# Relative values of cross attention kept with the query last, and the clearing of a buffer in channel attention moved behind a wait

### What is the reference?

```python
# cross attention: H = 16 heads of D = 64, TEXT = 77 keys, MAXREL = 16
sim = jnp.einsum('bihd,bjhd->bhij', q, k) * SCALE
dist = jnp.clip(jnp.arange(TEXT)[None, :] - jnp.arange(nq)[:, None], -MAXREL, MAXREL) + MAXREL
sim = sim + jnp.einsum('bihd,ijd->bhij', q, rel_k[dist]) * SCALE
attn = jax.nn.softmax(sim, axis=-1)
out = jnp.einsum('bhij,bjhd->bihd', attn, v)
out = out + jnp.einsum('bhij,ijd->bihd', attn, rel_v[dist])
...
return out.reshape(b, nq, INNER) @ Wo + bo

# channel attention: 16 heads of 8, on the layer norm of x
q = (x @ Wq + bq).reshape(b, h, dh, t)
k = (x @ Wk + bk).reshape(b, h, dh, t)
v = (x @ Wv + bv).reshape(b, h, dh, t)
attn = jax.nn.softmax(jnp.einsum('bhdt,bhds->bhts', k, v) * temperature, axis=-1)
out = jnp.einsum('bhdt,bhts->bhds', q, attn)
```

### What does the change do?

The SBUF buffer behind `near` is used through a second view, `rv_rows`, for the relative values: the query is now the innermost index, where it was the outermost. Both copies out of PSUM write through that view (runs of eight neighbours, or four in the last group), and the projection reads 92 neighbours for each batch where it read elements that lie 64 apart. The earlier uses of `near` are as before. In channel attention GpSimd waits until `xn_t` is complete before it clears `q_heads`.

```diff
@@ -731,6 +731,7 @@
         xn_t = sb("xn_t", [P, TOK])
         near = sb("near", [P, NEAR, BP])
         near_flat = near[:].rearrange("p i a -> p (i a)")
+        rv_rows = near_flat.rearrange("p (a i) -> p a i", i=NEAR)
         rel = sb("rel", [TEXT, B * H, NEAR])
         rel_b = sb("rel_b", [TEXT, 2, H, NEAR])
         ctx_in = sb("ctx_in", [P, 2, D])
@@ -981,7 +982,7 @@
             for i in range(0, NEAR, 16):
                 k = min(8, NEAR - i)
                 act.wait_ge(rv_done, i // 8 + 1)
-                nc.scalar.activation(near[:, i:i + k, :], pj[0].rearrange("p (i a) -> p i a", a=BP)[:, 0:k, :], ACT.Copy)\
+                nc.scalar.activation(rv_rows[:, :, i:i + k], pj[0].rearrange("p (i a) -> p a i", a=BP)[:, :, 0:k], ACT.Copy)\
                     .then_inc(rv_copied[0], 1)
             act.wait_ge(yt_done, 1)
             nc.scalar.activation(y_t[0], pj[0][:, 0:4 * NEAR].rearrange("p (b i) -> p b i", b=4), ACT.Copy)\
@@ -1096,7 +1097,7 @@
             for i in range(8, NEAR, 16):
                 k = min(8, NEAR - i)
                 dve.wait_ge(rv_done, i // 8 + 1)
-                nc.vector.tensor_copy(near[:, i:i + k, :], pj[1].rearrange("p (i a) -> p i a", a=BP)[:, 0:k, :])\
+                nc.vector.tensor_copy(rv_rows[:, :, i:i + k], pj[1].rearrange("p (i a) -> p a i", a=BP)[:, :, 0:k])\
                     .then_inc(rv_copied[1], 1)
             dve.wait_ge(yt_done, 2)
             nc.vector.tensor_copy(y_t[1], pj[1][:, 0:4 * NEAR].rearrange("p (b i) -> p b i", b=4)).then_inc(yt_ready[1], 1)
@@ -1283,7 +1284,7 @@
             for c in range(2):
                 for pair in range(PAIRS):
                     ins = nc.tensor.matmul(pj[c][:, 0:4 * NEAR], w_o[:, pair, :],
-                                           near[:].rearrange("p i (b a) -> p b a i", a=PAIRS)[:, 4 * c:4 * c + 4, pair, :],
+                                           rv_rows.rearrange("p (b a) i -> p b a i", a=PAIRS)[:, 4 * c:4 * c + 4, pair, :],
                                            start=(pair == 0), stop=(pair == PAIRS - 1))
                 ins.then_inc(yt_done, 1)
             for t in range(TILES):
@@ -1745,6 +1746,7 @@
         @block.gpsimd
         def _(pool):
             norm_rsqrt(nc, pool, norm)
+            pool.wait_ge(xnt_ready, 4)
             nc.gpsimd.memset(q_heads[:], 0.0).then_inc(q_zeroed, 1)
             pool.wait_ge(loaded, 16 * len(LOADS))
             nc.gpsimd.tensor_tensor(temp[:], temp[:], head_mask[:], ALU.mult).then_inc(temp_ready, 1)
```

### Where does the old version spend its time?

The page is one execution under the profiler, slowest core; times in us unless marked ns, Lnnn a source line. Parts: engine busy times, 40 slices in busy tenths (PEclk is TensorE's granted clock), DMA queues, the critical chain, the costliest instruction groups (busy, mean ns, idle before and its releaser), DMA issues. The chain is left out here.

```text
span 1997.6 us, 34811 instructions
## 1 busy us (share of the span) xinstructions
PE 1706.2 (85%) x9248; PEld 1279.8 (64%) x9248; DVE 1403.3 (70%) x2540; ACT 1268.1 (63%) x3944; POOL 1100.2 (55%) x1108
## 2 busy tenths in 40 slices
PE   5699999989999996899999999988888399997824
PEld 2465565555556554688888888854777278886623
DVE  6899989999999997366666666624222566665377
ACT  4689989989998995377777777622222245555223
POOL 1289979988998995065555556615344243131014
PEclk9599999999999998999999999988999699999965
DMA  1123323332332233100000001021444200001000
GB/s 40 48 97 102 101 87 102 101 97 97 100 104 90 100 104 123 47 4 8 9 8 8 7 5 37 2 73 65 130 152 160 58 1 1 0 0 47 0 18 21
DMA packets 65604, 117.81 MB, mean 59 GB/s; under 512 B 9315, under 2 KB 25835, under 8 KB 65115
## 3 DMA queue, kind: packets, MB, share of 16 engines
q1 hardware_dynamic: 59896, 94.24, 14.8%
q0 software_dynamic: 5600, 22.30, 3.3%
HBM read 108.27 MB, written 11.15 MB: 60 GB/s over the span
## 5 line engine op out<-in xcount | busy, mean ns | idle before, releaser
L288 POOL TENSOR_TENSOR m_work<-m_du,m_b_rows 128x1024 f32<-128x1024 f32 x256 | 605.1, 2364 | 142.8 <-DVE m_work L511 69.6
L511 DVE TENSOR_TENSOR_SCAN m_work<-m_banks,m_work 128x1024 f32<-128x1024 f32 x256 | 583.1, 2278 | 3.2 <-ACT m_banks L374 2.8
L374 ACT ACTIVATE m_banks<-m_delta,m_a_neg 128x510 f32<-128x510 f32 x512 | 332.6, 683 | 33.1 <-DVE m_work L511 2.8
L616 PE MATMUL m_banks<-m_ident,m_work 128*128 128x128 f32 x2048 | 276.4, 279 | 70.7 <-DVE m_y_last L502 51.0
L616 PEld LDWEIGHTS m_banks<-m_ident,m_work 128*128 128x128 f32 x2048 | 224.5, 143 | 159.8 <-DVE m_work L511 112.1
L963 ACT ACTIVATE c_e_b<-c_banks,c_nmax 128x77 f32<-128x77 f32 (+2 forms) x768 | 242.9, 341 | 74.1 <-DVE c_nmax L1066 73.2
L625 PE MATMUL m_banks<-m_hc,m_ident 128*128 128x512 f32 x512 | 263.3, 596 | 0.4
L875 POOL TENSOR_TENSOR c_e_b<-c_e_b,c_z_inv 128x154 f32<-128x154 f32 (+2 forms) x384 | 169.5, 470 | 161.7 <-DVE c_z_inv L1075 159.6
L388 ACT ACTIVATE m_hc<-m_banks,m_c_cols 128x256 f32<-128x256 f32 x512 | 213.0, 468 | 1.3 <-PE m_banks L616 1.1
L1780 ACT ACTIVATE h_e_b<-h_banks,h_nmax 128x256 f32<-128x256 f32 x256 | 118.9, 469 | 106.2 <-PE h_banks L1854 98.8
L626 PEld LDWEIGHTS m_banks<-m_hc,m_ident 128*128 128x128 f32 x512 | 97.6, 191 | 122.9 <-issue 122.9
(11 more groups left out here) (392 smaller groups left out, 2927.2 us busy)
## 6 DMA issues: line engine op xcount, KB each, us to landing
m_b_rows<-m_b_scratch SPq DMA_DIRECT2D x256, 256.0 KB, 3.1
c_weights<-in_c_weights SPq DMA_DIRECT2D x1, 3072.0 KB, 12.3
e_x_sorted<-in_e_fill SPq DMA_DIRECT2D x1, 2838.0 KB
e_rows<-e_x_sorted SPq DMA_DIRECT2D x22, 129.0 KB, 2.2
e_y_back<-e_y_pairs SPq DMA_DIRECT2D x8, 256.0 KB, 4.1
c_weights<-in_c_band SPq DMA_DIRECT2D x1, 1771.0 KB
c_v_b<-c_v_ap_scratch SPq DMA_DIRECT2D x8, 140.0 KB
x_res<-in_x SPq DMA_DIRECT2D x1, 1024.0 KB, 5.4
```

What stands on the lines that cost most here:

```text
L288: nc.gpsimd.tensor_tensor(bx[slot % 2].rearrange("p (k n) -> p k n", k=CT), du[:, :, cols], over_k(b_rows[:, slot, :]), ALU.mult).then_inc ...
L374: ins = nc.scalar.activation(time(decay[slot % 2])[:, 2 * k:2 * k + 2, 1:], time(delta[:, k, cols])[:, :, 1:], ACT.Exp, scale=a_neg[:, k, ...
L511: nc.vector.tensor_tensor_scan(state[slot], decay[slot], bx[slot], 0.0, ALU.mult, ALU.add)\
L616: ins = nc.tensor.transpose(turned_block(i)[:, k * P:(k + 1) * P], state[slot % 2][:, k * QUARTER + i * P:k * QUARTER + (i + 1) * P], iden ...
```

### What were the times without the change?

| What | Before |
|---|---|
| median of 3 runs | 2002.53 us (2002.44 to 2002.82) |
| the profiled execution's own time | 1999.36 us |
| its span | 1997.6 us |
| busy: TensorE, weight loads | 1706.2 us, 1279.8 us |
| busy: VectorE, ScalarE, GpSimd | 1403.3 us, 1268.1 us, 1100.2 us |
| mean granted clock of TensorE | 0.938 of full speed |

### What happened to the run time?

Change in run time: -0.42%.

The kernel after took 1991.62 us (median of 5 runs, 1990.51 to 1996.54), the kernel before 2002.47 us beside it. The ratio is 0.9958 with a 95% interval of [0.9945, 0.9972]: faster by 8.4 us, between 5.6 and 11.0, some 0.4%. (The two medians lie 10.85 us apart; the ratio of the runs, which is not that of their medians, gives the smaller 8.4.) The profiled execution took 1991.37 us with a span of 1989.6 us, where before it was 1997.6.

What follows compares the result with a forecast made beforehand. TensorE was taken to bound the tail of cross attention. Savings of nearer 8.0 us there and 2.9 us in channel attention sum to 10.9: 2002.5 - 10.9 = 1991.6 us, range 1989.0 to 1995.5.

Steps and rivals of the forecast that it cites:

- The stride, and not the clock, sets the pace of the strided projection: Last projection of cross attention: its stride of 64 elements, not the clock, makes a pass take about 0.62 us.
- The clock starts low, so 8.0 us are saved and not 10: Same projection: half speed for some seven passes, about 3.9 us, then 8.7 for 25; 7.4 us saved, nearer 8.0.
- the full clock: Same projection: TensorE granted full clock throughout would save some 2 us more than counted.
- The copies that write short runs cost nothing: Copies before the projection: ScalarE idled 3.25 us before a copy of 0.60, so only the last could show.
- The clear behind the last copy gives 2.9 us: Channel attention: moving GpSimd's 3.51 us clear away from the last four normalizations, 4.00 us instead of 1.11, saves 2.9 us.
- The rival, that the clear then delays the staging of the values: Channel attention: staging loses what VectorE gains; with slow passes and transposes, about 2004.5 us; chance of slower 0.02.
- The sum of 10.9 us reaches the end: Whole kernel: both savings lie on the path through the barriers between stages, so 2002.5 - 10.9 = 1991.6 us.

### Why was the prediction right?

The main cause of the gain is the read of the moving operand: with the query innermost, TensorE reads neighbours in SBUF, and the 32 passes of the last projection of cross attention fell from 20.08 to 10.13 us. With that view alone the kernel was 9.4 us faster (6.4 to 12.4). The whole change measured 8.4 us (5.6 to 11.0), against 10.9 forecast. That the median of 1991.62 us lies on the forecast 1991.6 is in part luck: single executions of the kernel after took from 1982.97 to 1999.36 us, and two errors of the sum cancel, as told below.

- *The stride, and not the clock, sets the pace of the strided projection.* Right, and the reason is now narrower. It took 20.08 us when the clock began at 0.56 and 20.06 us when it was 1.00 from the start. At full clock a pass of 368 columns takes 0.31 us for neighbours, 0.32 for pairs of neighbours, 0.33 at a stride of two elements, and 0.65, 0.65 and 0.62 us at strides of 4, 63 and 64 elements. In these layouts a pass is fast where at least every second column lies 4 or 8 bytes behind the one before it, and slow where all lie 16 bytes or more apart. The Trainium skill, in "Advanced Engine Details and Errata", section "SBUF Cachelines", says that SBUF has 16-byte lines and that at least two hits on a line are needed to absorb the latency of the memory; the traces here agree, with 0.33 us at a stride of 8 bytes against 0.65 at 16. No run tried a stride of 12 bytes. That nothing else runs beside the projection is not quite so: ScalarE copies its first bank meanwhile, 0.48 us, which holds nothing up.
- *The clock starts low, so 8.0 us are saved and not 10.* This is the term that was mis-sized. I took the granted clock of 0.56 over the first 3.90 us as part of the program. It is not: in the profile after, the clock was 1.00 from the first pass and 9.95 us were saved; in a second profile of the same kernel it began at 0.56, the projection took 11.83 us, and 8.2 us were saved. The prediction named the full clock as a case worth some 2 us more, and that is the case that the first profile shows.
- *The copies that write short runs cost nothing.* Right: the copy of a full bank took 597 ns on ScalarE and 691 ns on VectorE, before and after.
- *The clear behind the last copy gives 2.9 us.* Right: the last four normalizations went from 4.00 to 1.11 us, and with the clear moved alone the first query projection came 12.31 us after the start of its stage instead of 15.2; the kernel was 2.8 us faster (0 to 5.6, so that the rows carry this more than the time does). A single normalization had stood still for nearly the whole clear, 3.43 us where the median is 0.34. The Trainium skill, in "SBUF — State Buffer", section "Who interferes with whom", says that VectorE in its two-port modes and GpSimd exclude each other for a whole instruction; this row agrees with it. No run shows in which mode the normalization ran.
- *The rival, that the clear then delays the staging of the values.* It didn't: GpSimd idled 3.98 us between the clear, with the small product behind it, and the first staging copy.
- *The sum of 10.9 us reaches the end.* The time came out, but not by these terms alone. The traces show 9.95 + 2.89 = 12.8 us in the two changed places, and a span that is 8.0 us shorter. In the same pair of profiles the stage of the experts, which isn't changed, took 244.1 us where it took 239.2. My low size for the projection and this loss pull against each other. The stage varies by itself, 244.1 and 251.4 us in two profiles of the kernel after and 239.2 and 242.5 in two of the kernel before, most of it in its loop over the expert groups; in the longest, TensorE's granted clock in that loop was 0.94 instead of 0.99. What comes first there, the low clock or the longer loop, stays open. Whether the stage's earlier start also makes it longer stays open too: three profiles with the fast projection lie at 243.6 us and above, three without at 242.5 and below, and that is too few to tell.

### What carries over to other kernels?

Lay out the moving operand of an fp32 matmul so that columns come at least in pairs of neighbours or at a stride of two elements; whole rows of neighbours aren't needed. The sign to look for is a pass that takes twice as long as one with as many columns that reads neighbours, both at full clock. Let a long clear on GpSimd run where VectorE waits for somebody else, not beside its short copies and scalings. Compare the lengths of stages and not only the ends: a stage that varies by itself can hide or feign some microseconds.

### What did the runs show of the hardware?

- At half clock the strided read costs next to nothing: a pass took 0.62 us at stride 64 under a granted 0.56 and 0.61 us for pairs of neighbours under 0.50. Here the layout pays only where TensorE is granted its full 2.4 GHz.
- The same program was granted different clocks at the same place in different executions: the kernel before began its strided projection at 0.56 in one profile and at 1.00 in the other, the kernel after its read of neighbours at 1.00 and at 0.56.
- A stride of two elements is only 4% slower than neighbours, 0.325 against 0.312 us a pass (4.88 us for 15 passes, and 9.66 us for 31, from the start of the first at 1310.72 to the load at 1320.38, which starts with the last).
